# A four-layer fused kernel: its set-up stage is rebuilt, and its transfers change queues

**Trace summary.** The page is one execution under the profiler, slowest core; times in us unless marked ns, Lnnn a source line. Parts: engine busy times, 40 slices in busy tenths (PEclk is TensorE's granted clock), DMA queues, the critical chain, the costliest instruction groups (busy, mean ns, idle before and its releaser), DMA issues.

```text
span 1317.3 us, 53620 instructions
## 1 busy us (share of the span) xinstructions
PE 1236.6 (94%) x22255; PEld 1182.9 (90%) x22256; DVE 898.1 (68%) x5787; ACT 444.5 (34%) x2246; POOL 120.1 (9%) x120
## 2 busy tenths in 40 slices
PE   6387999999999999999999999999999999999975
PEld 6237999999999999999999999999999999999864
DVE  3243777777777777777777777777777777777555
ACT  1001333333333333333333333333333333333322
POOL 2410000000000000000000000000000000000000
PEclk9697999999999999999999999999999999999755
DMA  9411000011011001010111100111101100100000
GB/s 346 161 25 22 16 15 27 27 27 27 27 27 27 24 7 26 28 27 27 27 27 27 25 5 27 27 28 27 27 27 27 27 7 23 28 27 23 6 6 6
DMA packets 30325, 45.14 MB, mean 34 GB/s; under 512 B 8040, under 2 KB 24880, under 8 KB 28800
## 3 DMA queue, kind: packets, MB, share of 16 engines
q1 hardware_dynamic: 26784, 32.72, 8.7%
q0 software_dynamic: 3296, 8.98, 2.0%
HBM read 36.71 MB, written 4.72 MB: 31 GB/s over the span
## 4 chain that ended last, share of the span: by engine, by line
PE 88%; DVE 5%; SPq 3%; ACT 1%; issue 1%; DMA 1%; POOL 0%; DVEq 0%
PE bank L389 46%; PE gate_rh L389 31%; PE gate_z L389 10%; DVE state L984 1%; ACT rg L712 1%; DVE rhp L968 1%; DMA gates_t<-comb_rows 1%; DVE comb L842 1%; SPq L278 1%; DVE scaled L840 1%; DVE comb_rows L846 0%; SPq L271 0%; SPq L277 0%; DMA gates<-gates_t 0%; ACT hin L712 0%
## 5 line engine op out<-in xcount | busy, mean ns | idle before, releaser
L389 PEld LDWEIGHTS gate_rh<-state,whp 128*128 128x128 f16 x6144 | 233.6, 97 | 46.3 <-DVE state L984 34.3
L389 PE MATMUL gate_rh<-state,whp 128*128 128x8 f16 x6144 | 248.5, 167 | 26.7 <-DVE state L984 26.5
L712 ACT ACTIVATE rg<-gate_rh 128x16 f32<-128x16 f32 x512 | 94.2, 184 | 487.6 <-PE gate_rh L389 487.6
L389 PEld LDWEIGHTS gate_rh<-rhp,whp 128*128 128x128 f16 x6144 | 231.4, 97 | 16.2 <-DVE rhp L968 10.4
L389 PE MATMUL gate_rh<-rhp,whp 128*128 128x8 f16 x6144 | 236.6, 167 | 7.4 <-DVE rhp L968 7.4
L968 DVE SCALAR_TENSOR_TENSOR rhp<-rg,hist 128x16 f16<-128x16 f32 x512 | 89.6, 175 | 185.1 <-ACT rg L712 181.9
L389 PE MATMUL bank<-ge,rw 128*128 128x128 f32 x1024 | 165.4, 292 | 19.9 <-DVE ge L870 19.9
L389 PE MATMUL gate_z<-state,whp 128*128 128x16 f16 x4096 | 180.5, 177 | 0.0
L389 PE MATMUL bank<-xt,rw 128*128 128x128 f32 x1024 | 160.8, 292 | 6.7 <-DVE sa L851 4.8
L712 ACT ACTIVATE zg<-zsum 128x16 f32<-128x16 f32 x512 | 110.6, 216 | 166.3 <-DVE zsum L973 166.3
L978 DVE TENSOR_SCALAR zin<-zg,nsscale 128x16 f32<-128x16 f32 x512 | 124.6, 243 | 58.1 <-ACT zg L712 43.5
(11 more groups left out here) (155 smaller groups left out, 1636.5 us busy)
## 6 DMA issues: line engine op xcount, KB each, us to landing
gates<-gates_t SPq DMA_DIRECT2D x32, 512.0 KB, 5.3
aw<-in_aw SPq DMA_DIRECT2D x4, 2048.0 KB, 19.9
xt<-in_xT POOLq DMA_DIRECT2D x32, 128.0 KB, 5.6
out<-osb POOLq DMA_DIRECT2D x32, 128.0 KB, 3.6
rw<-in_rw SPq DMA_DIRECT2D x2, 1024.0 KB, 11.9
sw<-in_sw SPq DMA_DIRECT2D x3, 512.0 KB, 8.3
wh<-in_wh SPq DMA_DIRECT2D x3, 256.0 KB, 9.4
wx<-in_wx SPq DMA_DIRECT2D x3, 256.0 KB, 18.9
```

What stands on the lines that cost most here:

```text
L389: return pe.matmul(o, w, x, start=start, stop=stop, skip_group_check=True)
L712: return act.activation(o, i, f, **kw)
```

**Old kernel.**

| | before |
|---|---|
| the profiled execution's time | 1319.18 us |
| its span | 1317.3 us |
| PE, PEld, DVE busy | 94%, 90%, 68% of the span |
| ACT, POOL busy | 34%, 9% |
| granted TensorE clock, mean | 0.953 |
| first three of 40 slices of PE | 6, 3, 8 tenths, then 9 |
| DMA share in 0:20, 20:40, 40:60 us | 0.87, 1.01, 0.42 |
| longest single wait of PE | 19.9 us, on DVE's `ge` (expert outputs times gates) |

**Task.**

```python
def L0(x, t_emb):                     # mixture of experts, per token
    shared = (silu(x @ sw1.T) * (x @ sw3.T)) @ sw2.T
    s = sigmoid(x @ router_w.T + t_emb @ router_t_w.T)
    topk_idx = top_k(s + router_bias, 2)          # 2 of 8 experts
    combine = s at topk_idx, divided by their sum
    H = gelu(einsum('nd,ehd->enh', x, rw1))
    return (shared + einsum('end,ne->nd', einsum('enh,edh->end', H, rw2), combine)) / 3
def L1(v, q):                         # Haar levels, gated and inverted: v + v*gate
    gate = sigmoid(silu(q @ W1.T + b1) @ W2.T + b2)
    return v + v * gate
def L2(x, ada_emb):                   # adapter of rank 8, per sequence
    h = gelu(layernorm(ada_emb) @ W1 + bias1)
    a1, b1, a2, b2 = split((h @ W2 + bias2), 4)   # each (8 sequences, 256, 8)
    mid = gelu(x @ base_down + (x @ a2) @ b2.T)
    return x + mid @ base_up.T + (mid @ b1) @ a1.T
def L3(X, h0):                        # gated recurrence over 512 tokens
    for t in range(512):
        Z = sigmoid(xz[t] + H @ Whz.T + bhz); R = sigmoid(xr[t] + H @ Whr.T + bhr)
        H = Z * H + (1 - Z) * tanh(xh[t] + (R * H) @ Whh.T + bhh)
        Y[t] = H @ Whq.T + bhq
for layer in (L0, L1, L2, L3):
    x = x + layer(x, cond)
```

**Change tried.** The adapter's rows are no longer made as 8 partitions and spread by transfers. The conditioning activations `ah` lie in a wider tile with zeros around them, and a matmul with a shifted view of 32 columns of it writes one group of 32 partitions (4 ranks by 8 sequences); four such groups, one above the other, fill 128 partitions with the rows of two adapter matrices at once, 32 matmuls of 256 columns for each pair. Their bias is added by VectorE from PSUM. The 16 copies to `wrow` and 32 transfers to `low` go. Products with a2 and b1 use one 128-wide tile, and so do b2 and a1.

ScalarE's queue issues the gate transfers of blocks 0 and 1. The routers of blocks 0 and 1 are computed early and their gates follow one another on VectorE. The loads of SyncE have a new order, and the input blocks and output stores of the loop move from GpSimd's queue to SyncE's, where the gates of the later blocks stay. The rest of TensorE's set-up is reordered: pair 0 of the adapter comes ahead of the second half of block 0's experts, the whole of block 1's experts ahead of block 0's adapter, pair 1 inside that, and the finish of block 1's experts moves out of the loop's first step.

```diff
 @block.sync
+            load_x((0, 0), 0)
+            load_x((0, 1), 1)
             sp.dma_start(sw1[:], a["sw1"]).then_inc(l0w_in, 16)
...
+            sp.dma_start(rw1[:], a["rw1"]).then_inc(l0r_in, 16)
             for g in range(3):
                 sp.dma_start(wh[:, g], a["wh"][g]).then_inc(rec_in, 16)
...
+            load_aw2(2)
+            sp.dma_start(sw2[:], a["sw2"]).then_inc(l0o_in, 16)
+            sp.dma_start(rw2[:], a["rw2"]).then_inc(l0o_in, 16)
+            load_aw2(1)
...
+            load_aw2(3)
+            load_aw2(0)
             for g in range(3):
                 sp.dma_start(wx[:, g], a["wx"][g]).then_inc(wx_in, 16)
...
-            spread_gates(0)
-            for at, i in enumerate(LOW_ORDER):
-                sp.wait_ge(wrow_dve, 4 * (at + 1))
-                for b in range(B):
-                    src = wrow[b:b + 1, at % 2].rearrange("b (r d) -> b r d", r=RANK)
-                    sp.dma_start(low[b * RANK:(b + 1) * RANK, i, :], src).then_inc(low_in[i], 16)
-            for r in range(1, BLOCKS):
-                spread_gates(r)
+            def body(m, par, has_y, has_l23, has_l0, has_router):
+                if m[1] == 0:
+                    spread_gates(2)
+                if has_router:
+                    sp.wait_ge(x1_done, count(later(m, 1), 1))
+                    load_x(later(m, 3), 1 - par)
+                if has_y:
+                    store(later(m, -1))
+                if has_router:
+                    spread_gates(m[1] + 3)
 @block.tensor
+            def adapt(p):
+                for slot in range(2):
+                    pe.wait_ge(ad2_in[PAIRS[p][slot]], 16)
+                for r in range(4):
+                    for k in range(KC):
+                        for t in range(4):
+                            at = (PAIRS[p][t // 2] * RANK + t % 2 * 4 + r) * D
+                            i = mm(pair_ps[p][t * SPAN:(t + 1) * SPAN], ah[:, k, SPAN - B - r * B:2 * SPAN - B - r * B],
+                                   aw2[:, k, at:at + D], r == 0 and k == 0, r == 3 and k == KC - 1)
+                i.then_inc(adapt_pe, 1)
...
-            for c in range(ADAPT // 512):
...
-                for k in range(KC):
-                    i = mm(spare[c % 3][0:B, :], ah[:, k], aw2[:, k, at:at + 512], k == 0, k == KC - 1)
-                i.then_inc(adapt_pe, 1)
-            l0_whole_a((0, 1), 1)
+            adapt(0)
+            l0_whole_b((0, 0))
+            pe.wait_ge(low_dve, 1)
+            for k in range(KC):
+                i = mm(gate_rh[0][:, k * P:(k + 1) * P], low[:, 0, k * P:(k + 1) * P], ident[:], True, True)
+            i.then_inc(lowT_pe, 1)
+            shared_up((0, 1), 1)
+            gated_up((0, 1), 1)
+            experts_up((0, 1), 1)
+            l0_whole_b((0, 1))
...
+            mid_base(m0)
+            pe.wait_ge(ready_dve, 4)
+            low_in_rank(x2, u_done)
+            adapt(1)
+            pe.wait_ge(low_dve, 2)
+            mid_low(m0)
...
 @block.scalar
             gelu_experts(m0, 1, E47, ex47_done, pe47_done)
+            comb_to_dram(0)
             gelu_experts(m0, 0, A1, ex03_done, pe03_done)
+            gates_to_all(0)
+            comb_to_dram(1)
+            gates_to_all(1)
 @block.vector
+            def add_low_bias(p):
+                dve.wait_ge(adapt_pe, p + 1)
+                dve.tensor_tensor(low[:, p], pair_ps[p], abias[:, p], ALU.add).then_inc(low_dve, 1)
```

More of the change, by code:

```diff
@@ L31 @@
 Z, R, H = range(3)
-LOW_ORDER = (2, 1, 3, 0)
+PAIRS = ((2, 1), (3, 0))
+SPAN = 32
 EPS_GATE, EPS_LN = 1e-9, 1e-5
@@ L95, in build @@
         iota = sb("iota", [P, EXPERTS])
-        own = sb("own", [BR, TOK])
+        own = sb("own", [P, TOK])
         cond_tok = sb("cond_tok", [P, KC, TOK])
@@ L111, in build @@
         cT = sb("cT", [P, KC, B])
[L112 to L115, removed]
+        ah = sb("ah", [P, KC, 2 * SPAN - B])
+        low = sb("low", [P, 2, D])
+        a2b1 = sb("a2b1", [P, KC, P])
         xt = sb("xt", [P, 2, KC, TOK])
@@ L193, in build @@
         z_ps = [t[:, :].rearrange("p (a k t) -> p a k t", a=HPARTS, k=KC) for t in gate_z]
-        spare = (gate_rh[0], gate_z[0], gate_rh[1])
+        pair_ps = (gate_rh[1][:, 0:D], gate_z[1][:, 0:D])
         A1, A3, E47, E5 = (ps(f"bank{i}") for i in range(4))
         y_ps = E47[:, 0:KC * TOK].rearrange("p (k t) -> p k t", k=KC)
-        score_ps = E47[:, KC * TOK:KC * TOK + EXPERTS]
+        score_ps = (E47[:, KC * TOK:KC * TOK + EXPERTS], gate_z[0][:, 0:EXPERTS])
         l0_ps = E5[:, 0:KC * TOK].rearrange("p (k t) -> p k t", k=KC)
@@ L212, in build @@
         comb_out = sem("comb_out")
+        l0w3_in, l0o_in, own_in = (sem(n) for n in ("l0w3_in", "l0o_in", "own_in"))
         gates_in = sem("gates_in")
@@ L217, in build @@
         ad2_in = [sem(f"ad2_in{i}") for i in range(4)]
-        low_in = [sem(f"low_in{i}") for i in range(4)]
-        split_w, setup_pe, setup_act, setup_dve, wrow_dve, adapt_pe, lowT_pe, ready_dve = (
-            sem(n) for n in ("split_w", "setup_pe", "setup_act", "setup_dve", "wrow_dve", "adapt_pe", "lowT_pe",
+        split_w, setup_pe, setup_act, setup_dve, low_dve, adapt_pe, lowT_pe, ready_dve = (
+            sem(n) for n in ("split_w", "setup_pe", "setup_act", "setup_dve", "low_dve", "adapt_pe", "lowT_pe",
                              "ready_dve"))
@@ L250, in _, with load_x, load_aw2 @@
         def _(sp):
+            def load_x(m, par):
+                at = token_start(m)
+                sp.dma_start(xt[:, par], a["xT"][:, :, at:at + TOK]).then_inc(x_in[par], 16)
+            def load_aw2(i):
+                columns = slice(i * RANK * D, (i + 1) * RANK * D)
+                sp.dma_start(aw2[:, :, columns], a["aw2"][:, :, columns]).then_inc(ad2_in[i], 16)
             sp.dma_start(cond_tok[:], a["cond_tok"]).then_inc(cond_in, 16)
@@ L254, in _ @@
             sp.dma_start(rw[:], a["rw"]).then_inc(l0_in, 16)
+            load_x((0, 0), 0)
+            load_x((0, 1), 1)
+            sp.dma_start(sw1[:], a["sw1"]).then_inc(l0w_in, 16)
             sp.dma_start(lnab[:], a["lnab"]).then_inc(ad_in, 16)
             sp.dma_start(aw1[:], a["aw1"]).then_inc(ad_in, 16)
[L257 to L261, removed]
+            sp.dma_start(sw3[:], a["sw3"]).then_inc(l0w3_in, 16)
             sp.dma_start(iota[:], a["iota"]).then_inc(const_in, 16)
             sp.dma_start(rbias[:], a["rbias"].partition_broadcast(P)).then_inc(const_in, 16)
-            sp.dma_start(own[:], a["own"]).then_inc(const_in, 16)
+            sp.dma_start(rw1[:], a["rw1"]).then_inc(l0r_in, 16)
             for g in range(3):
@@ L268, in _ @@
             sp.dma_start(bh[:], a["bh"]).then_inc(bias_in, 16)
-            for i in LOW_ORDER:
-                columns = slice(i * RANK * D, (i + 1) * RANK * D)
-                sp.dma_start(aw2[:, :, columns], a["aw2"][:, :, columns]).then_inc(ad2_in[i], 16)
-            for b in range(B):
-                sp.dma_start(abias[b * RANK:(b + 1) * RANK], a["abias"]).then_inc(abias_in, 16)
+            load_aw2(2)
+            sp.dma_start(sw2[:], a["sw2"]).then_inc(l0o_in, 16)
+            sp.dma_start(rw2[:], a["rw2"]).then_inc(l0o_in, 16)
+            load_aw2(1)
+            sp.dma_start(abias[:], a["abias"]).then_inc(abias_in, 16)
+            sp.dma_start(own[:], a["own"]).then_inc(own_in, 16)
             sp.dma_start(down[:], a["down"]).then_inc(l2_in, 16)
             sp.dma_start(up[:], a["up"]).then_inc(l2_in, 16)
+            load_aw2(3)
+            load_aw2(0)
             for g in range(3):
@@ L279, in _, with store @@
             sp.dma_start(bq[:], a["bq"]).then_inc(bq_in, 16)
+            def store(m):
+                at = token_start(m)
+                sp.wait_ge(out_done, count(m, 1))
+                sp.dma_start(out[:, :, at:at + TOK], osb[:]).then_inc(stored, 16)
             def spread_gates(r):
                 sp.wait_ge(gating, GATE_OPS * (r + 1))
-                if r > 0:
-                    sp.wait_ge(gates_in, 16 * r)
+                sp.wait_ge(gates_in, 16 * r)
                 sp.dma_start(gates_dram, comb_rows[:]).then_inc(comb_out, 16)
                 sp.wait_ge(comb_out, 16 * (r + 1))
-                if r > 0:
-                    sp.wait_ge(ge47_done, r)
-                    sp.wait_ge(ge03_done, r)
+                sp.wait_ge(ge47_done, r)
+                sp.wait_ge(ge03_done, r)
                 sp.dma_start(gates[:], gates_dram.rearrange("(q e) j -> q e j", q=QUADS)[:, 0:EXPERTS]
                              .partition_broadcast(P)).then_inc(gates_in, 16)
-            spread_gates(0)
-            for at, i in enumerate(LOW_ORDER):
-                sp.wait_ge(wrow_dve, 4 * (at + 1))
-                for b in range(B):
-                    src = wrow[b:b + 1, at % 2].rearrange("b (r d) -> b r d", r=RANK)
-                    sp.dma_start(low[b * RANK:(b + 1) * RANK, i, :], src).then_inc(low_in[i], 16)
-            for r in range(1, BLOCKS):
-                spread_gates(r)
+            sp.wait_ge(x1_done, 1)
```

(196 more changed lines are left out.)

43 lines of the change are left out of this document (10 added, 33 removed).

**Predicted.** The change was taken to act in the set-up, hardly touching the recurrence's 1195 us chain between TensorE, VectorE and ScalarE. Sum: 1319.1 - 9 - 19 - 8 - 0.5, about 1282 us, range 1266 to 1297.

**Outcome.** The edit saved 3.4% of the run time.

The kernel after takes 1273.23 us (median of four runs, 1272.24 to 1275.08) against 1318.61 us before (four runs): a ratio of 0.9661 with a 95% interval of 0.9642 to 0.9679, 45.4 us less.

What follows compares the result with a forecast made beforehand.

Steps and rivals of the forecast that it cites:

- Gates off SyncE's queue: Set-up: block 0's gates, issued from ScalarE's queue, no longer stand behind the load issues; 8 to 10 us less.
- The adapter's matmuls: Set-up: 27.6 us of matmuls and copies become about 9, part fitting into a wait for the gates; 18 to 20 less.
- The 9: Set-up: time taken for the adapter's new matmuls in four column groups, 9 us.
- the hidden part: Set-up: the part of the adapter's new 9 us said to fit into a wait for the gates; no size given.
- Its bounds for all the matmuls: Set-up, adapter: 27.6 us if the column groups run one after another, 6.9 if all at once.
- Router work and the adapter's rows off the chain: Set-up, 17.5 us up to the transposed rows: only block 1's projections and second half return, some 9; 8 less.
- half a microsecond for the end: Kernel's end: a quicker store gains about half a microsecond.
- The other side: Loop: input load behind the gates lands 2 us late, stalling 29 blocks, 58 us; about 1340 us; slower overall 0.04.
- The expected 2 to 3 us to spare: Loop: the input load was expected to land 2 to 3 us before the router that reads it.

**Why the prediction was right, and which terms were mis-sized.**

The time fell because the set-up's chain is 43 us shorter, and the largest part of it is the adapter: its matmuls held the chain for 27.6 us before and hold it for 4.5 after. Two things do that, and either alone does most of it. Half of the matmuls (pair 0 of the adapter's matrices) now run while block 0's experts wait for their gates, and all of them run in four column groups at the same time. With the groups issued one after another the kernel took 1278.0 us, with the first half moved behind the wait 1275.7, with both undone 1292.9, against 1273.2: together they are worth 19.7 us of the 45.4.

**What bounds the kernel.** The prediction put the whole effect into the set-up and left the loop alone. That was right: the recurrence begins at 78.69 instead of 121.96 us, and 28 blocks of the loop take 1034.0 us instead of 1035.2.

**Gates off SyncE's queue, 8 to 10 us less.** Right: block 0's gated experts, the matmuls that wait for the gates, begin 8.2 us earlier. With these transfers back behind the loads the kernel took 1278.95 us, 5.7 more, and the loop began 6.9 us later. It was also right that the packets still meet the weight loads: 512 KB of gates took 15.97 us with the DMA engines fully busy (share 1.02) and about 5 in the loop. The Trainium skill, "DMA: Bandwidth & Descriptors", section "Queues, rings and completion order", says that a DMA engine takes turns between the queues that have work for it; the trace agrees as far as it goes, since the 16 KB in front took 7.65 us on a queue of its own and 15.4 behind the loads, there issued 10.7 us later and so not in the same traffic.

**The adapter's matmuls, 18 to 20 us less.** The direction and the mechanism were right and the size was too small: 23 us left the chain. The prediction took 9 us for the new matmuls and said that part of it fits into a wait for the gates. The 9 were close: pair 0 took 5.90 us and pair 1 3.66. The term that was mis-sized is the hidden part: 27.6 less 9 is already 18.6, so 18 to 20 counts next to nothing as hidden, where pair 0 is hidden whole and pair 1 with the wait for its rows leaves 4.5 us. Its bounds for all the matmuls, 6.9 us at once and 27.6 one group after another, held: at the full clock two pairs take 7.3 and 23.0. The Trainium skill, "TensorE: Matmul & The Clock Gate", Part 3, gives a speed-up of 2.38 for three column tiles; no run here has three; with the four of this case, pair 1 at 3.66 against 11.50 us one after another is 3.1. What the prediction did not see is that the hiding and the groups do the same work twice over, so that neither, undone alone, costs more than 4.8 us. The place alone is worth little because pair 0 in four groups is short; the groups alone are worth little because the slow pair 0 stays hidden and the clock gives back 1.3 of pair 1's 7.8 us.

**Router work and the adapter's rows off the chain, 8 us less.** Right in kind, and the trace gives 10.2 for block 1's stretch, but the near agreement is partly luck. The prediction let a stretch of 17.5 us shrink to 9 of projections and their second half. What came back in line took 13.7, of which the expert matmuls alone are 12.5. Against that stands a term that the prediction left out: the 5.4 us in which block 1's experts were finished right ahead of the loop before are gone from there. It also named transfers, router work and up-projections without telling them apart. Of the kernel before, VectorE's order alone was worth 6.6 us: with the adapter's rows handled ahead of block 2's router gates, and all else as before, it took 1311.7 us instead of 1318.3. VectorE was at that router, here in its order of time before the change (start us, us, what):

```profile
97.77 0.17 DVE L810 TENSOR_SCALAR exp<-expn 128x8 f32<-128x8 f32 x1 [1.75 <-POOL expn L319]
100.93 0.21 DVE L846 STREAM_TRANSPOSE comb_rows<-comb 128x32 f32<-128x32 f32 x1
101.13 1.22 DVE L1116 TENSOR_TENSOR low<-low,abias 64x1024 f32<-64x1024 f32 x1
```

The add that TensorE's wait for the adapter's rows (6.59 us) ended with starts right behind the last of the router's operations.

**What the sum left out.** It had half a microsecond for the end; the loop and the end gave 3.3, and block 0's adapter and projections another 2.5, in a stretch that ran at a granted clock of 0.85 before (105.3 to 116.6 us) and 1.00 after (65.4 to 78.7 us); the 8 matmul records of its base matrix (`x,down`) took 1.91 us before and 1.13 after. Of the 3.3, the first block, now without the finish of block 1's experts, gave 1.0. The 28 blocks gave 1.2, about what one block of 38.27 us before is above the others, which take about 36.9. The last 1.1 lie behind the last router, in a tail whose length also differs by 3 us between kernels that do the same work there (143.6 us after, 140.5 with the adapter's first half moved behind the wait). No run settles these 3.3 us.

**The other side, a stall of the input load in the loop at 1340 us.** It did not come. In the block at 597 us the load, issued 0.43 us behind the gates on the same queue, landed 5.6 us after its issue, and its reader came 8.7 us after it. The expected 2 to 3 us to spare were 2.0 to 3.8 over the 28 loads of the loop: right.

**What stays open.** The runs cover 19.7 us (hiding and groups), 5.7 us (queue of the gates) and, on the kernel before, 6.6 us (VectorE's order). If these add up, the other 13 us or so are read from the traces alone: 3.5 that two pairs, one group after another and with their waits, take less than the old 27.6 (24.0), the 2.5 and 3.3 above, and the rest of block 1's and the gates' stretches. No run undid the new order of the loads alone, or moved the loop's loads and stores back to GpSimd's queue.

**What to carry to other kernels.**

When a wait on the chain is set by transfers, work that depends on neither side of it can be put there, and from then on its own speed hardly counts; a change that both hides work and makes it faster should be priced once, not twice. A wait that a profile books to a tile's producer can be the producer's place in its engine's order, so look at what that engine did just before. Small transfers on the critical path belong on a queue that has no bulk loads ahead of them.

**What the runs showed of the hardware.**

- A slower stage can pay part of its price back through TensorE's clock. With the adapter's first half at 13.49 us instead of 5.90, TensorE went on without the 4.96 us of idling that it had otherwise, the granted clock in the next stretch (46 to 52 us) was 1.00 instead of 0.59, and the 32 matmul records there took 3.74 instead of 6.40 us; what came behind began 1.3 us earlier.
- Whether column groups overlapped hung on program order: the same 64 records of TensorE took 3.66 us with the group as the innermost loop, so that neighbours lie in different groups, and 11.50 with it as the outermost.
- A small transfer was slow behind bulk loads of its own queue: 16 KB took 15.4 us there, 7.65 on another engine's queue while weight loads ran, and 1.4 on SyncE's queue in the loop.
